# Combining stage: the query features made in halves, the rows normalised one group earlier

## What was changed

PE: the product for a half of q is made between the tiles of the next group, one half after its second tile, the other after its fourth. ACT: phi(q) of a half at a time, one in the next group and one in the group after; normalising group g + 1 stands between the tiles of group g; the loop has no last extra turn. DVE joins the halves three groups late, and SP stores them three groups late. There is one more buffer for x and one more for the normalised rows.

```diff
--- before.py
+++ after.py
@@ -1797,7 +1797,7 @@
 def combine_and_project(nc, T, C):
 
 
-    NX, NY, NL, NH = 4, 6, 3, 3
+    NX, NY, NL, NH = 5, 6, 4, 3
     with Stage(nc) as c:
         x1_t = sb(c, nc, "d_x1", [P, NX, J, D])
         yg_t = sb(c, nc, "d_yg", [P, NY, J, D])
@@ -1859,7 +1859,7 @@
 
             for g in range(NX):
                 load(g)
-            for g in range(G + 2):
+            for g in range(G + 3):
                 if g < G:
                     sp.wait_ge(S["x2"], g + 1)
                     sp.dma_start(rows(T["x2"], g), x1_t[:, g % NX]).then_inc(x2o[g % NX], 16)
@@ -1867,11 +1867,12 @@
                     store_xn(g - 1)
                 if 1 <= g and g - 1 + NX < G:
                     load(g - 1 + NX)
-                if g >= 2:
+                if 2 <= g <= G + 1:
                     store_hp(g - 2)
-                    sp.wait_ge(S["qt"], g - 1)
-                    sp.dma_start(T["pq"][(g - 2) * P:(g - 1) * P, :], q_t[:, g % 2].rearrange("p k n -> p (k n)"))\
-                        .then_inc(qo[g % 2], 16)
+                if g >= 3:
+                    sp.wait_ge(S["qt"], g - 2)
+                    sp.dma_start(T["pq"][(g - 3) * P:(g - 2) * P, :], q_t[:, (g - 3) % 2].rearrange("p k n -> p (k n)"))\
+                        .then_inc(qo[(g - 3) % 2], 16)
             for sems, n in ((x2o, NX), (xno, NL), (hpo, NH), (qo, 2)):
                 for b in range(n):
                     sp.wait_ge(sems[b], 16 * len(range(b, G, n)))
@@ -1923,6 +1924,12 @@
                     o = pe.transpose(pt[i % 2][:, k, :], xl_t[:, g % NL, j, k * P:(k + 1) * P], C["ident"][:, :])
                 o.then_inc(S["pt"], 1)
 
+            def query(g, n):
+                after(pe, S["qe"], KC * (g - 1) + n + 1)
+                for k in range(KC):
+                    o = pe.matmul(pq[n][:, :], wq[:, k, n * P:(n + 1) * P], tr_t[:, g % 2, k, :], start=(k == 0), stop=(k == KC - 1))
+                o.then_inc(S["mq"], 1)
+
             turn(0)
             for i in range(G * J):
                 if i + 1 < G * J:
@@ -1933,14 +1940,10 @@
                     o = pe.matmul(php[i % 4][:, 0:EW], tr_t[:, i // J % 2, k, i % J * P:(i % J + 1) * P], wh[:, k, :], start=(k == 0),
                                   stop=(k == KC - 1))
                 o.then_inc(S["mm"], 1)
-                if i % J == J - 1:
-                    g = i // J
-                    after(pe, S["qe"], g)
-                    for n in range(KC):
-                        for k in range(KC):
-                            o = pe.matmul(pq[n][:, :], wq[:, k, n * P:(n + 1) * P], tr_t[:, g % 2, k, :], start=(k == 0),
-                                          stop=(k == KC - 1))
-                    o.then_inc(S["mq"], 1)
+                if i % 2 == 1 and i >= J:
+                    query(i // J - 1, i % J // 2)
+            for n in range(KC):
+                query(G - 1, n)
 
         @block.scalar
         def _(act):
@@ -1953,13 +1956,11 @@
                     o = act.mul(yg_t[:, g % NY, j], yg_t[:, g % NY, j], C["w"][:, g * J + j:g * J + j + 1])
                 o.then_inc(S["z"], 1)
 
-            def queries(g):
-                act.wait_ge(S["mq"], g + 1)
+            def query(g, n):
+                act.wait_ge(S["mq"], KC * g + n + 1)
                 after(act, S["qt"], g)
-                for n in range(KC):
-                    act.activation(qe[:, n, :], pq[n][:, :], ACT.Exp, bias=bq[:, n:n + 1])
-                    o = act.activation(qr[:, n, :], pq[n][:, :], ACT.Relu, bias=bq[:, n:n + 1])
-                o.then_inc(S["qe"], 1)
+                act.activation(qe[:, n, :], pq[n][:, :], ACT.Exp, bias=bq[:, n:n + 1])
+                act.activation(qr[:, n, :], pq[n][:, :], ACT.Relu, bias=bq[:, n:n + 1]).then_inc(S["qe"], 1)
 
             def norm(g):
                 act.wait_ge(S["rs"], g + 1)
@@ -1972,7 +1973,7 @@
 
             def turned(i):
                 act.wait_ge(S["pt"], i + 1)
-                after(act, S["mq"], i // J - 1)
+                after(act, S["mq"], KC * (i // J - 1))
                 act.copy(tr_t[:, i // J % 2, :, i % J * P:(i % J + 1) * P], pt[i % 2][:, :, :]).then_inc(S["tr"], 1)
 
             def save(i):
@@ -1985,20 +1986,24 @@
 
             scale(0)
             scale(1)
-            for g in range(G + 1):
+            norm(0)
+            for g in range(G):
                 if g + 2 < G:
                     scale(g + 2)
-                if g > 0:
-                    for i in range(g * J - J, g * J):
-                        turned(i)
-                        if i > 0:
-                            save(i - 1)
-                        if i % J == 1 and g > 1:
-                            queries(g - 2)
-                if g < G:
-                    norm(g)
+                for i in range(g * J, g * J + J):
+                    turned(i)
+                    if i > 0:
+                        save(i - 1)
+                    if i % J == 0 and g > 1:
+                        query(g - 2, 1)
+                    if i % J == 2 and g > 0:
+                        query(g - 1, 0)
+                    if i % J == 1 and g + 1 < G:
+                        norm(g + 1)
             save(G * J - 1)
-            queries(G - 1)
+            query(G - 2, 1)
+            for n in range(KC):
+                query(G - 1, n)
 
         @block.vector
         def _(v):
@@ -2032,7 +2037,7 @@
                 step.then(v.tensor_scalar(ve[:, g % 2], mv[:, g % 2, :, 1], LN_EPS, None, ALU.add))
 
             def queries(g):
-                v.wait_ge(S["qe"], g + 1)
+                v.wait_ge(S["qe"], KC * g + KC)
                 after(v, qo[g % 2], 16 * (g // 2))
                 v.scalar_tensor_tensor(q_t[:, g % 2], qe[:, :, :], 1.0, qr[:, :, :], ALU.min, ALU.add).then_inc(S["qt"], 1)
 
@@ -2044,9 +2049,9 @@
             for g in range(G):
                 combine(g)
                 scales(g)
-                if g > 1:
-                    queries(g - 2)
-            for g in range(G - 2, G):
+                if g > 2:
+                    queries(g - 3)
+            for g in range(G - 3, G):
                 queries(g)
```

## What the kernel has to compute

```python
x = x + _L0_ffn_ref(_layernorm(x))                # y of the experts: gathered, weighted, nan_to_num, added
xn = _layernorm(x)
x = x + _L1_gnn_ref(xn, ...) + _L1_mix_ref(xn, ...)
...
hp = xn @ W1.T                                    # in _L1_gnn_ref, with two scores per head from it
...
q = elu(xn @ wq + bq) + 1                         # in _L1_mix_ref: phi(q)
```

## The kernel as it stood

| | before |
|---|---|
| time, median of 3 | 5244.46 us |
| profiled execution: its time, its span | 5248.35 us, 5246.6 us |
| busy share of the span: PE, DVE, ACT, POOL | 66%, 52%, 33%, 39% |
| DMA, mean over the span | 182 GB/s |
| first and last copy of a transpose in this stage (L1976) | 2152.8 us, 2723.8 us |

### Its profile

One profiled execution on the slowest core, in us unless ns is written; L12 is line 12 of the kernel. 1 busy time (PEld: TensorE's weight loads), 2 busy tenths in 40 slices (PEclk: granted clock), 3 DMA queues, 4 the chain that ended last, 5 costly groups with the idle time before them and its releaser, 6 DMA issues. The chain is left out here.

```text
span 5246.6 us, 54525 instructions
## 1 busy us (share of the span) xinstructions
PE 3450.7 (66%) x14541; PEld 2535.6 (48%) x14542; DVE 2726.0 (52%) x7969; ACT 1732.8 (33%) x3911; POOL 2023.8 (39%) x2037
## 2 busy tenths in 40 slices
PE   6867666646989995477757986966650001059998
PEld 5655445534656663344436765855540001036665
DVE  7899678810000001577757886758778994000101
ACT  2278623324232224555543332323330000012222
POOL 0076567743233300555537620046525421731111
PEclk9977678877999997688888987989985555579999
DMA  7799687623122113677747744768867872831111
GB/s 250 265 333 320 192 271 251 210 73 104 33 68 61 51 31 92 208 219 218 219 162 218 225 163 173 246 230 299 281 244 260 280 262 91 311 136 59 60 48 50
DMA packets 316953, 953.27 MB, mean 182 GB/s; under 512 B 69605, under 2 KB 116938, under 8 KB 303810
## 3 DMA queue, kind: packets, MB, share of 16 engines
q1 hardware_dynamic: 211058, 701.68, 38.5%
q0 software_dynamic: 100208, 222.99, 15.4%
q10 hardware_dynamic: 5472, 26.15, 1.2%
HBM read 495.70 MB, written 486.42 MB: 187 GB/s over the span
## 5 line engine op out<-in xcount | busy, mean ns | idle before, releaser
L1767 ACT ACTIVATE m_ht<-m_ph,m_b 128x448 f32<-128x448 f32 (+1 forms) x608 | 373.5, 654 | 970.0 <-PE m_ph L1710 861.6
L1719 PE MATMUL m_py<-m_w,m_ht 128*112 128x256 f32 (+1 forms) x3136 | 685.0, 379 | 0.0
L1710 PE MATMUL m_ph<-m_xt,m_w 128*128 128x448 f32 (+1 forms) x1568 | 647.9, 572 | 26.6 <-issue 19.6
L1719 PEld LDWEIGHTS m_py<-m_w,m_ht 128*112 128x112 f32 (+1 forms) x3136 | 567.8, 182 | 102.0
L1784 DVE TENSOR_TENSOR m_yt<-m_py,m_b 112x1024 f32<-112x1024 f32 x56 | 68.6, 1224 | 963.6 <-PE m_py L1719 777.5
L1710 PEld LDWEIGHTS m_ph<-m_xt,m_w 128*128 128x128 f32 x1568 | 304.0, 194 | 345.6 <-issue 343.1
L1703 PE MATMUL m_pxt<-k_ident,m_xe 112*128 112x112 f32 (+1 forms) x624 | 98.8, 315 | 424.7 <-DMA m_xe<-t_packed 218.7
L977 POOL DMA_INDIRECT e_msg<-t_z,k_lane_i x235 | 244.8, 1042 | 335.0 <-POOLq L90 226.6
L2349 PE MATMUL s_pc<-s_cnt,k_ones 128*128 128x1 f32 x66 | 19.3, 362 | 473.9 <-DVE s_cnt L2376 401.8
L1703 PEld LDWEIGHTS m_pxt<-k_ident,m_xe 112*128 112x128 f32 (+1 forms) x624 | 84.7, 172 | 457.2 <-DMA m_xe<-t_packed 218.8
L1787 DVE TENSOR_TENSOR m_yt<-m_py,m_b 128x1024 f32<-128x1024 f32 x20 | 24.5, 1224 | 525.3 <-PE m_py L1719 525.3
(11 more groups left out here) (396 smaller groups left out, 8372.5 us busy)
## 6 DMA issues: line engine op xcount, KB each, us to landing
t_sums<-e_run SPq DMA_DIRECT2D x94, 660.0 KB, 3.7
t_sel<-g_row SPq DMA_DIRECT2D x40, 1028.0 KB
s_rows<-t_sel SPq DMA_DIRECT2D x40, 1028.0 KB
f_s<-t_sums SPq DMA_DIRECT2D x47, 660.0 KB
t_hp<-f_hp SPq DMA_DIRECT2D x47, 645.0 KB, 3.1
t_sums<-e_run SPq DMA_DIRECT2D x47, 645.0 KB, 5.8
t_slots<-h_blank ACTq DMA_DIRECT2D x38, 672.0 KB
m_xe<-t_slots SPq DMA_DIRECT2D x57, 448.0 KB
```

Of the source, the lines that this page charges most:

```text
L1710: i = pe.matmul(ph[f % 2][:, 0:J * r], w1[:, slot, k, f * P:(f + 1) * P], xt[:, k, :], start=(k == 0), stop=(k == KC - 1))
L1719: i = pe.matmul(py[b][0:r, j, :], ht[:, f, j * r:(j + 1) * r], w2[:, slot, f, :], start=(f == 0), stop=(f == FC - 1))
L1767: act.activation(ht[:, f, :], ph[f % 2][:, 0:J * r], func, bias=b1[:, slot, f:f + 1]).then_inc(s_ht, 1)
```

## On the chip

Change in run time: -2.3%.

The changed kernel takes 5120.76 us, the median of 4 runs (5115.86 to 5128.86), against 5244.73 us for the kernel before on the same chip. The ratio is 0.9768, with a 95% interval of 0.9751 to 0.9784: 124 us, or 2.3%, faster. The combining stage accounts for it, in the one profiled execution of each kernel. From the first to the last copy of a transpose on ACT the stage ran 571.0 us before (2152.8 to 2723.8) and 446.6 us after (2149.9 to 2596.5), 124.4 us less.

A forecast was written before the change was run, and what follows sets the result against it. The prediction took a ping-pong between PE and ACT to bound the combining stage: 14.3 us a group falling to 12.2 saves 2.1 us times 40, 84 us, about 80 after allowing for the DMA engines, giving 5165 us, range 5130 to 5210.

The forecast's parts named there:

- the ping-pong of PE and ACT: Combining stage before the change: PE and ACT waiting for each other in turn set the period of 14.3 us a group.
- DVE's wait of 3.1 us a group: Combining stage before the change: DVE waits for ACT, 85.7 us in 28 groups; without this wait DVE needs 11.2 us.
- PE's waits of 4.2 us a group would mostly go: Combining stage: PE's waits for ACT's late work, 68.5 + 48.4 us in 28 groups, should mostly vanish.
- The next limit would be DVE at 11.2 us: Combining stage after the change: DVE without its wait, 14.3 - 3.1 = 11.2 us a group, named among the next limits.
- The period taken as 12.2 us: Combining stage after the change: 12.2 us a group, chosen from a traced 11.5 to 12.8; saves 2.1 us a group.
- the 4 us that it left for the DMA engines: Whole kernel: the saving of 84 us was lowered to about 80 us because the DMA engines would be at 0.9.
- traced through the new order: Combining stage: following one group through the changed order by the profile's durations gave a period of 11.5 to 12.8 us.
- the product at 6.0 us a group and a half at 3.0: PE's product of q: 221 matmuls of 747 ns, about 6.0 us a group, cut into two blocks of 3.0 us.
- The wait that it expected, of phi(q) for a half product: ACT after the change: its half of phi(q) must wait for a half product before the next odd tile is copied.
- the DMA engines would be too full at 0.9: Combining stage: DMA engines need 0.76 x 14.3 = 10.9 us a group if never idle; they would be at 0.9.
- POOL was read too low: Combining stage before the change: POOL was counted as working 8.4 us a group, and waiting 3.8 us for ACT.
- The way to the other side: Two PE-ACT meetings a group costing PE 2.4 us each: 10.2 + 2 x 2.4 = 15.0 us, near 5272 us; slower 0.03.

## Looking back

### Why the prediction was wrong in size and right in kind

**The main cause of the gain.** Before the change PE and ACT waited for each other in turn in every group: ACT up to 5.2 us for the transpose behind the block of q's product, PE 2.4 us for the normalised rows and 1.7 us for a copy that stood behind phi(q). With these waits gone or turned into slack, the two engines run beside each other until DVE is the limit, whose work and gaps take 11.2 us a group. The stage's period fell from 14.36 to 11.24 us, and 39.75 x 3.12 = 124 us is the whole gain. The greater part of it comes from normalising the rows early, with ACT's long pieces spread between the tiles: with PE's product left in one block the kernel took 5139.0 us, 105 us less than before. The product in halves with late rows took 5202.4 us, 42 us less; and early rows with one block, but phi(q) and the rows back to back on ACT, 5202.7 us.

**What bounds the stage before: right.** The prediction named the ping-pong of PE and ACT. That DVE's wait of 3.1 us a group was only beside it is shown by the late join and the added buffers alone: 5244.4 us against 5244.3 us.

**PE's waits of 4.2 us a group would mostly go: right in effect, wrong in detail.** PE still waits for ACT's copies, 37.8 us in 200 us of 17.75 groups, 2.1 us a group. They cost nothing now, since ACT in its turn waits 1.7 us a group for DVE.

**The next limit would be DVE at 11.2 us: right.** The prediction had this term, 14.3 us less DVE's wait of 3.1, and the period came out at 11.24 us. DVE's part is shown by lightening it: without the cleaning of the experts' rows, 4.8 us of DVE's work a group, the kernel took 5084.5 us and the period 10.50 us. That it was DVE and not POOL or the DMA engines is shown by the last groups of the changed stage: there POOL was busy for 16.75 of 40 us and the DMA engines at 0.52, and a group still took 11.24 us.

**The period taken as 12.2 us: the step that failed.** The prediction set it 1.0 us above the limit that it had just named. 5165 us is 44 us too long: 40 x 1.0 us, and the 4 us that it left for the DMA engines. Two reasons stood behind it. The first was that PE and ACT, traced through the new order, would hold the period at 11.5 to 12.8 us. The prediction put the product at 6.0 us a group and a half at 3.0, a count of matmuls times their mean of 747 ns. This is the term that was too large: the matmuls overlap, and the trace before has PE busy with the product for 131.1 us in 28 groups, 4.7 us a group or 2.4 a half. After the change four matmuls took 68.6 x 4 / 140 = 2.0 us on average, most halves 1.88 us, so a group's product was 6.0 - 3.9 = 2.1 us shorter than the prediction had it: 1.3 us by the overlap, and 0.8 us that the change brought. The prediction left that out: the granted clock rose from 0.85 to 0.97, and all of PE's work fell from 10.2 to 9.1 us a group. The wait that it expected, of phi(q) for a half product, came to 0.2 us in 200 us; the copy behind it waited instead, 21.7 us in 200 us, in time that ACT had to spare. How the tracing got from its durations to 11.5 us is not on record, so how much each of these is worth in it stays open. It is shown that PE and ACT can do better than 11.5 us in this very order: with only DVE's cleaning left out they ran at 10.50 us, where POOL was the limit, and at 9.6 us in the last groups, where POOL had only its scatters left. The second was that the DMA engines would be too full at 0.9. In the changed stage they were at 0.85 and 284 GB/s, and with DVE lightened at 0.92 and 296 GB/s, so they were not what held it.

**POOL was read too low.** The prediction counted its 8.4 busy us a group, and not the 0.3 us between its calls. With them POOL is full in the changed stage, 156.8 us busy and 43.3 us between calls in 200 us; but no engine waited for it there.

**The way to the other side did not come about.** A meeting in front of each half of phi(q) would have cost PE 2.4 us twice a group. In the changed stage phi(q) waits for no product, 0.2 us once in 200 us; the copy for the next transpose does, up to 2.8 us at a time, and ACT has that time to spare.

**What the parts are worth.** The order of the pieces on ACT matters more than cutting either of them. With one block and early rows, moving the rows from right behind phi(q) to one tile later took the kernel from 5202.7 to 5139.0 us. Cutting PE's block, with the places on ACT that go with it, brings the other 18 us. Cutting phi(q) on ACT brings nothing: in one piece, with PE's halves, 5121.4 us.

### What to carry to other kernels

When no engine is full and two of them wait for each other in turn, list the waits of both in one period: with one such meeting left, or a new one made by the order of the pieces, a kernel here kept a third of the gain, and with the pieces kept apart it had most or all of it, so what a part brings alone says little of its worth. The period to expect then is the fullest engine's time without its waits, with the gaps between its instructions: that held here for DVE (11.2 us expected, 11.24 measured). Add something for the two that have just been freed only where their own times are as long, and take these from busy time, not from a count times a mean, where instructions overlap. To tell which of two full engines is the limit, look for who waits for it, and for a stretch in which one of them has less to do. And before cutting a long piece of work, look at what stands right behind it in its engine's order: moving that by one tile was worth 64 us in the kernel with one block, and cutting the piece nothing in the kernel with halves.

### What the runs showed of the hardware

The same eight matmuls of q's product in one block took 4.0 to 5.5 us in the kernel before (4.76 on average of 23 whole blocks in 2230 to 2560 us). In the kernel with early rows, one block, and phi(q) and the rows back to back they took 3.6 to 4.6 us (3.90 on average of 25). In both a part of the matmuls ran at the lower level of the clock, about 1060 ns against 592 ns each: 2.8 of the eight in a block before, 0.7 in the other. PE in one group of the kernel before, by the timeline:

```profile
2407.44 0.69 PE L1923 MATMUL d_pt<-k_ident,d_xl 128*128 128x128 f32 x2 [2.44 <-ACT d_xl L1969]
...
2409.68 5.53 PE L1941 MATMUL d_pq<-d_tr,d_wq 128*128 128x512 f32 x8
```

And in the other, whose block at 2408.05 us took 3.69 us:

```profile
2404.35 1.72 PE L1940 MATMUL d_php<-d_wh,d_tr 128*128 128x264 f32 x4 [3.67 <-ACT d_tr L1976]
...
2406.29 1.97 PE L1940 MATMUL d_php<-d_wh,d_tr 128*128 128x264 f32 x4
```

In the first of these blocks the granted clock was 0.64 (2409.7 to 2415.0 us); in the other kernel it was 0.57 over the small products behind the wait (2404.3 to 2408.0) and 0.98 over the block (2408.1 to 2411.7). So the longer wait cost the block less: the slow stretch behind it fell on two of the smaller products, 1.72 and 1.97 us where the others of a group mostly took 1.06. A wait of PE cost more than its own length here, and which work paid for it depended on what stood behind the wait. The length of a wait alone doesn't give the loss: in the kernel before, blocks behind the same wait of 2.44 us, begun 2.2 us after its end, took 4.03 us in one group and 5.53 in another. What decides between them is not shown. A half of four matmuls takes 1.88 us in most groups of the changed stage, at a granted clock of 0.97.

POOL's indirect transfers of 128 rows each take 1.0 to 1.2 us on average and 0.3 us more before the next one. With DVE lightened, 149 of them filled 200.0 us, 8 x 200.0 / 149 = 10.7 us for the eight of a group, close to the period of 10.50 us over the whole stage; the busy time alone, 154.75 of 200 us, shows POOL as 77% busy there. A scatter took 993 ns on average with DVE lightened and 1232 ns beside DVE's full work in the changed stage; why is not shown.
